# One plane of K written by ScalarE, the second copied by DMA

### What does this kernel compute?

```python
# _L0_xattn_ref: x (8, 512, 256) normalized, context (8, 1024, 192), 8 heads of 64
q = (x @ Wq).reshape(B, Nq, HEADS, DIM_HEAD)
k = (context @ Wk).reshape(B, context.shape[1], HEADS, DIM_HEAD)
v = (context @ Wv).reshape(B, context.shape[1], HEADS, DIM_HEAD)
sim = jnp.einsum('bihd,bjhd->bhij', q, k) * SCALE
attn = jax.nn.softmax(sim, axis=-1)
out = jnp.einsum('bhij,bjhd->bihd', attn, v)
...
# then a mixture of experts: 8 experts of 256x512x256, top 2 of 8, and a shared one
x = x + jnp.tanh(g_xattn[0]) * _L0_xattn_ref(...)
x = x + jnp.tanh(g_ffn[0]) * _L0_ffn_ref(...)
```

### What was edited?

ScalarE's cast of K writes plane 0 only, 64 x 512 instead of 2 x 64 x 512 elements. SyncE then issues, for each head and half, a DMA from plane 0 to plane 1 of the same tile, 64 rows of 2,048 bytes (128 KB). The score products of a pair wait for all four of its copies. The row maxima read plane 0 alone and have no new wait.

```diff
+        k_again = sem("k_again")
...
+            def repeat_k(b, p, half):
+
+                cols = slice(512 * half, 512 * half + 512)
+                for e in range(2):
+                    rows = slice(DH * e, DH * e + DH)
+                    sp.wait_ge(k_sb, 2 * ((b * PAIRS + p) * KH + half) + e + 1)
+                    sp.dma_start(k2[p % 2][e][rows, 1, cols].bitcast(F32), k2[p % 2][e][rows, 0, cols].bitcast(F32)
+                                 ).then_inc(k_again, 16)
+
             def element(b, first, last):
                 for w in range(PAIRS):
+                    ahead = not (last and w == PAIRS - 1)
+                    nb, np_ = (b, w + 1) if w < PAIRS - 1 else (b + 1, 0)
                     if w == 0 and not first:
                         load_residual(b - 1)
                     if w == 0 and not last:
                         load_x(b + 1)
+                    if ahead:
+                        for half in range(KH):
+                            repeat_k(nb, np_, half)
                     if w == PAIRS - 1 and not first:
                         store_x1(b - 1)
                     if w == 1 and not last:
...
                     for e in range(2):
-                        if not (last and w == PAIRS - 1):
-                            max_to_row(b if w < PAIRS - 1 else b + 1, 2 * ((w + 1) % PAIRS) + e)
-
+                        if ahead:
+                            max_to_row(nb, 2 * np_ + e)
+
+            for half in range(KH):
+                repeat_k(0, 0, half)
...
-                    nc.scalar.copy(k2[p % 2][e][rows, :, cols], psW[JOB["k", half]][rows, :].unsqueeze(1)
-                                   .broadcast_to([DH, 2, 512])).then_inc(k_sb, 1)
+                    nc.scalar.copy(k2[p % 2][e][rows, 0, cols], psW[JOB["k", half]][rows, :]).then_inc(k_sb, 1)
...
                     pe.wait_ge(k_lo_ok, 4 * (b * PAIRS + h // 2) + 4)
+                    pe.wait_ge(k_again, 16 * 4 * (b * PAIRS + h // 2 + 1))
```

### What does the profiler show before the change?

How to read it: one execution, slowest core, us unless ns; L and a number is a source line. 1 busy time by engine, 2 the same in 40 slices (tenths; PEclk the granted TensorE clock), 3 DMA queues, 4 the chain that set the end, 5 groups by cost and what they waited for, 6 DMA issues and landing times.

```text
span 1654.1 us, 25152 instructions
## 1 busy us (share of the span) xinstructions
PE 1549.2 (94%) x5912; PEld 1083.6 (66%) x5913; DVE 888.2 (54%) x2017; ACT 852.3 (52%) x1510; POOL 621.2 (38%) x564
## 2 busy tenths in 40 slices
PE   3899999999999999999999999999999679999997
PEld 2666676667666667666676676667666447777765
DVE  4567566556754665467456645664563334444443
ACT  3477657556655675567456746665565112222221
POOL 3143333433442334333523343243336334444444
PEclk9999999999999999999999999999999799999999
DMA  4000000100010001000100010010001823333432
GB/s 118 14 13 14 26 14 14 39 26 13 13 39 26 13 13 39 26 13 13 65 7 6 17 61 13 0 32 32 1 1 51 281 91 63 62 64 62 65 62 33
DMA packets 50782, 64.25 MB, mean 39 GB/s; under 512 B 15641, under 2 KB 40354, under 8 KB 50594
## 3 DMA queue, kind: packets, MB, share of 16 engines
q1 hardware_dynamic: 36002, 45.47, 8.9%
q0 software_dynamic: 13440, 16.96, 5.9%
q10 hardware_dynamic: 1280, 1.19, 0.3%
HBM read 40.18 MB, written 24.32 MB: 39 GB/s over the span
## 4 chain that ended last, share of the span: by engine, by line
PE 77%; issue 9%; ACT 8%; DVE 4%; DMA 1%; POOL 1%; ACTq 0%; POOLq 0%; SPq 0%; DVEq 0%
PE psMS L1117 9%; PE bank L1323 8%; PE bank L1339 7%; PE bank L1159 7%; PE bank L1141 5%; PE bank L1142 5%; PE bank L1080 4%; PE bank L1210 4%; PE bank L1126 3%; PE bank L1221 3%; PE bank L1167 3%; PE bank L1164 3%; PE bank L1163 3%; ACT k L535 2%; ACT probs L568 2%
## 5 line engine op out<-in xcount | busy, mean ns | idle before, releaser
L423 POOL TENSOR_TENSOR p_lo<-probs,p_hi 128x512 fp32r<-128x512 f32 x256 | 338.2, 1322 | 711.1 <-PE bank L1159 500.5
L568 ACT ACTIVATE probs<-bank 128x512 f32<-128x512 f32 x512 | 298.1, 598 | 267.3 <-PE bank L1142 253.0
L741 DVE TENSOR_REDUCE mhalf<-psMS 128x1 f32<-128x512 f32 x512 | 329.6, 685 | 142.6 <-PE psMS L1117 141.3
L1141 PE MATMUL bank<-q,k 128*128 128x512 f32 x512 | 265.3, 518 | 4.7 <-ACT probs L568 1.0
L1159 PE MATMUL bank<-probs,v 128*128 128x512 f32 x512 | 261.1, 591 | 0.0
L1117 PE MATMUL psMS<-k,q 128*128 128x512 f32 x512 | 218.5, 502 | 3.3 <-DVE mhalf L741 1.5
L1142 PE MATMUL bank<-q,k 128*128 128x512 f32 x512 | 201.8, 394 | 0.0
L1117 PEld LDWEIGHTS psMS<-k,q 128*128 128x128 f32 x512 | 152.1, 309 | 65.8 <-DVE mhalf L741 22.5
L535 ACT CAST k<-bank 64x1024 fp32r<-64x1024 f32 x128 | 128.8, 1006 | 51.3 <-PE bank L1095 49.7
L570 ACT ACTIVATE p_hi<-bank 128x512 fp32r<-128x512 f32 x256 | 152.9, 597 | 0.0
L1141 PEld LDWEIGHTS bank<-q,k 128*128 128x128 f32 x512 | 97.7, 191 | 77.5 <-issue 40.7
(11 more groups left out here) (187 smaller groups left out, 2241.9 us busy)
## 6 DMA issues: line engine op xcount, KB each, us to landing
xs<-slots_dram SPq DMA_DIRECT2D x72, 130.5 KB, 2.1
ctx_raw<-in_ctxT SPq DMA_DIRECT2D x8, 512.0 KB, 3.6
xin<-in_x SPq DMA_DIRECT2D x8, 512.0 KB, 4.5
x<-in_x SPq DMA_DIRECT2D x8, 512.0 KB, 3.3
out<-x SPq DMA_DIRECT2D x8, 512.0 KB, 2.7
w<-in_w1T SPq DMA_DIRECT2D x8, 512.0 KB, 8.6
w<-in_w2T SPq DMA_DIRECT2D x8, 512.0 KB, 9.6
ctx_raw<-in_ctxT SPq DMA_DIRECT2D x14, 256.0 KB, 3.7
```

Of the source, the lines that this page charges most:

```text
L423: nc.gpsimd.tensor_tensor(p_lo[:, s % 2, :], probs[:, s % NP, :], p_hi[:, s % NP, :].bitcast(F32), ALU.subtract).then_inc(p_lo_ok, 1)
L568: nc.scalar.activation(probs[:, s % NP, :], psS[s % 2][:], ACT.Exp, scale=SCALE).then_inc(exp_done, 1)
L741: nc.vector.reduce_max(mhalf[:, h % 2, half, t:t + 1], psMS[:, 512 * half:512 * half + 512], AX.X).then_inc(mx_done, 1)
L1141: nc.tensor.matmul(psS[s % 2][:], k[:, 0, cols], q[:, 0, :], start=True, stop=False)
```

### How long did it take before?

| what | value |
|---|---|
| median of 3 runs | 1655.19 us |
| profiled execution, its own time | 1656.05 us |
| its span | 1654.1 us |
| TensorE matmuls busy | 1549.2 us, 94% |
| VectorE busy | 888.2 us, 54% |
| ScalarE busy | 852.3 us, 52% |
| GpSimd busy | 621.2 us, 38% |
| mean granted clock of TensorE | 0.988 |
| chain that ended last, by engine | PE 77%, issue 9%, ACT 8%, DVE 4%, DMA 1%, POOL 1% |
| ScalarE's K casts, busy | 128.8 us, 128 instructions |
| HBM and DMA | 64.25 MB moved, 39 GB/s mean |

### What was expected?

TensorE was taken to set the attention pace, except where it waits behind ScalarE's K casts. Savings of 4.2 us an element, 34 us in eight, less what comes back, left about 19 us: 1636 us, range 1620 to 1650.

### What happened to the run time?

The kernel now needs 1.7% less time.

The changed kernel takes 1627.54 us (median of four runs, 1626.08 to 1629.29) against 1655.65 us of the kernel before in the same comparison: a ratio of 0.9831, 95% interval 0.9814 to 0.9848, so 28 us or 1.7% faster.

The account below looks back on a forecast made before the run.

Parts of the forecast that it names:

- The cast's new length: ScalarE's K casts, 1006 ns each, would take about 580; upper bound 54 us over 64 pairs of casts.
- The first half of K: Next exponential behind the casts: 0.4 us each in three windows, 0.75 where VectorE's row normalization stands behind the remainder.
- The second half: Path from second cast through VectorE's remainder to the product wanting the bank: about 0.75 us shorter in three of four windows.
- What comes back: Waits for Q casts, reciprocals and row maxima take back part of 34 us; somewhat more than half, about 19, stays.
- gross gain: Shorter waits at both halves of K, before anything is given back: 4.2 us an element, 34 us in eight.
- The copies off the path: A 130 KB transfer lands 2.1 us after issue; four copies have 20 us before the pair's first scores.
- The strongest way to the other side: SyncE holds the row of maxima behind the copies; first scores of 31 windows wait about 1 us more: 1668 us.

### Why was the prediction right, and which term was mis-sized?

The prediction was 1636 us, 1620 to 1650, and the changed kernel took 1627.54. The main cause: the cast of K's rounded part halved its output and went from 1006 to 580 ns, and TensorE had waited behind these casts in seven of the eight places of a batch element where K is made. (A pair of heads is a window of 16 steps, an element has four windows, and each window makes the next pair's K in two halves.) With the casts put back to both planes and the copies kept, the kernel took 1657.1 us beside 1656.71 of the kernel before; with the copies and their wait left out it took 1627.56, beside 1627.54 of the change. So the cast is the whole of the 28 us, to about 3 us either way.

- **The cast's new length.** Forecast from the Q cast (581 ns) as about 580. Measured 580.
- **The first half of K.** Forecast 0.4 us in three windows, as the next exponential stands behind the casts, and 0.75 in the window where VectorE's normalization of rows follows the remainder. Measured 0.38, 0.38, 0.38 and 0.74, together 14.2 us. With the change made for this half alone, the kernel took 1644.38 us, 12.3 less than before.
- **The second half.** Forecast 0.75 us in three windows and none in the last, by a path from the cast through VectorE's remainder to the TensorE product that wants K's PSUM bank. Measured 0.76, 0.75, 0.49 and 0, together 16.7 us. The remainder's path was right, its end only in part. In window 2 it ends at that product, and there the gain was 0.49: after the change TensorE has no gap left between K's last product and that one, so its own work is the limit. In windows 0 and 1 the longest way goes on from the remainders through the reciprocals to the first row maximum, which comes 0.74 us sooner, so the size came out right there by a way that the prediction did not name. The path through the exponential was 0.8 us shorter there (an estimate from the run told next) and could be left out. That holds only while it stays the shorter one: when ScalarE did the copies itself behind the casts, the remainders came as early as after the change, but the exponential came 0.43 us later than before. Windows 0 and 1 kept only 0.39 and 0.38, three places of the first half lost 0.43 us each, and the kernel took 1655.72 us, no gain that shows.
- **What comes back: the mis-sized term.** The prediction took 34 us of gross gain and gave back 15 ("somewhat more than half" was kept, 19 us, hence 1636). The gross gain was 30.9 us, close. Given back were 2.3 us in the first steps of elements and 1.8 in the other steps, 4.1 in all, and so the measured gain was 28 us and not 19. The forecast named waits for the Q casts, the reciprocals and the row maxima. The steps with these, and the window with much other work, keep their lengths to 0.02 us a step (mean of the six inner elements). The traces show why this can be: those waits begin with a TensorE product of their own (ScalarE's cast of Q starts when the last Q product ends), so when everything ahead comes sooner, the wait starts and ends sooner with it. That reading is argued from the unchanged step lengths; no run tested it. A wait for something that keeps its own time does absorb a gain, and there was one, which the prediction did not name: in window 2 VectorE's remainders of the first half stand behind other work of VectorE and start 2.30 us behind the start of the casts, before the change and after, and the next step gives back 0.11 us, 0.7 in all. Another 0.8 us is the price of the new wait for the copies. The 2.3 us in first steps are for the most part TensorE's granted clock, which fell in three elements instead of two.
- **The copies off the path.** Forecast 2.1 us from issue to landing and 20 us of room; measured 2.3 us and about 19. The Trainium skill, "SBUF — State Buffer", section "The DMA setup-cost knee (why "@ 1 MiB" ≠ asymptote)", fits a transfer as 2 us plus its bytes at 436 GB/s, its figure for all 16 ports. An estimate by that fit for 128 KB is 2.3 us. The trace has a median of 2.3 us (2.2 to 3.0), for copies of 64 rows.
- **The strongest way to the other side** was that the row of maxima is held back behind the copies in SyncE's order. It did not come: the first step of windows 1 to 3, where a late row would show, is as long as before to 0.01 us, and with the copies left out the kernel took 1627.56 us, as with them.

### What carries over to other kernels?

Price a shorter instruction at each place where it stands: list what waits behind it on its own engine (here an exponential) and on the next (here a remainder), follow both to the point where the bottleneck has need of both, and let the longest way, before and after the change, set the time. One of these ways is the bottleneck's own work: at the first half of K 0.85 us off the exponential's way was worth 0.38, as TensorE's products then set the pace. A way that is not the longest can be left out only as long as the change doesn't lengthen it. Then don't discount the sum by a share for waits that begin at the bottleneck's own instructions: they moved along with it, and here 26.8 of 30.9 us of local gain arrived. Look instead for waits that hang on work with a time of its own. A second copy of a tile that is wanted only many microseconds later is cheap for a DMA and dear for an engine in the path: 128 copies of 128 KB cost nothing that the times show, and the same copies on ScalarE (617 ns each) took away all of the gain that could be measured.

### What did the runs show that was not expected?

TensorE's granted clock falls at the start of some elements. In the third to the seventh element the first Q products come after 2.0 to 2.3 us without a TensorE instruction, and in some elements they then take 3.4 to 3.6 us instead of 1.98; the idle time ahead is as long in the elements where they don't. The stretches of 7.5 us after the first scores of three elements of the kernel before (columns: stretch, length, busy time of PE, PEld, DVE, ACT, POOL, granted clock, DMA share, GB/s):

```profile
500.40:507.90 7.50, 5.47 (x14) 2.71 (x13) 0.85 (x2) 1.23 (x5) 3.63 (x2) 0.77 0.41 142
661.60:669.10 7.50, 5.50 (x21) 3.53 (x20) 1.30 (x3) 2.86 (x7) 3.64 (x2) 1.00 0.41 142
821.10:828.60 7.50, 5.50 (x14) 2.76 (x13) 0.85 (x2) 1.39 (x5) 3.63 (x2) 0.77 0.40 142
```

And of four elements of the kernel after:

```profile
333.40:340.90 7.50, 5.18 (x13) 2.64 (x11) 0.85 (x2) 1.31 (x4) 3.62 (x2) 0.77 0.41 142
491.30:498.80 7.50, 5.36 (x20) 3.43 (x19) 1.12 (x3) 2.72 (x7) 3.64 (x2) 1.00 0.40 142
647.30:654.80 7.50, 5.39 (x13) 2.67 (x12) 0.85 (x2) 1.28 (x4) 3.62 (x2) 0.78 0.40 142
805.00:812.50 7.50, 5.26 (x20) 3.33 (x19) 1.10 (x3) 2.62 (x7) 3.64 (x2) 1.00 0.39 142
```

A granted clock of 0.77 is the mean over a stretch partly at the lower of the two levels (1.2 and 2.4 GHz); 13 or 14 matmul records fit where 20 or 21 do otherwise. In the profiled runs it came in two elements before and in three after, every second one, and such an element's first step takes 7.97 to 8.25 us instead of 6.30 to 6.55. One such element more is most of the 2.3 us given back in first steps. Whether it depends on the change or only on where the element's start falls stays open; with the casts put back to both planes and the copies kept it came in two elements again, but in the fifth and the seventh instead of the fourth and the sixth.

The wait that the change adds on TensorE has a small price of its own. The last step of an element's first window, which ends behind such a wait, is 0.12 to 0.13 us longer in all four kernels that have the wait, with DMA copies or without, and only 0.01 in the one without it. Over the eight elements that is 0.8 us; behind the other windows nothing shows.
